# Where output blocks stand in the attention loop, which engine sums them, and the order of work behind the loop

### Which function is being tuned?

```
mod = silu(c) @ wmod                      # sa, ca, ga, sb, cb, gb, each 512 wide
h   = layernorm(x) * (1 + ca) + sa
q, k, v = h @ dequant(qw_q), h @ dequant(qw_k), h @ dequant(qw_v)   # 32 query heads, 8 key/value heads of 128
q, k = rope(q), rope(k)                   # q*cos + rotate_half(q)*sin
attn = softmax(causal(q k^T / sqrt(128)))
x   = x + ga * ((attn v) @ dequant(qw_o))
h   = layernorm(x) * (1 + cb) + sb
x   = x + gb * ((silu(h Wg) * (h Wu)) Wd)
# dequant(w) = (w - 8) * scale, one scale for 128 rows of a column
```

### What does the change do?

1. *Blocks* (`block_slots`). In units 0 to 3 the two blocks stay in tiles 2 and 3, but are taken by ACT and POOL; unit 3's block of tile 2 moves from KV to PROJ. In units 4 to 7 the six blocks, so far 2, 0, 2, 2 in the four tiles, become 1, 1, 2, 2, and in tile 3 the PROJ block comes ahead of the CTX block. The last unit has 0, 2, 0, 1 for 0, 1, 0, 2; group 7's unit 5 has two in each tile as before. Blocks left for the end change engine.
2. *Value matmuls* (`pv_parts`). Where the unit before is a wide one, the second part of its left half moves from tile 0 to tile 1, save for the last two units.
3. *Query* (ACT). The first part of a query is taken out at the end of tile 0 where the quarter is early, else in tile 1 as before.
4. *Behind the loop*. PE: the last unit's value matmuls at once behind the last transposes, then the blocks. DVE: remainder of the last tile, statistics, scaling of the last context, first tokens one by one between the block sums. ACT: context parts ahead of the blocks' copies. POOL: the gates' copies behind the last-but-one context. Nothing is computed otherwise.

```
 def block_slots(g, u, t):
-    if g + 1 < NKV and u < HPG:
-        return {2: [("KV", "DVE")], 3: [("CTX", "DVE")]}.get(t, [])
     if u < HPG:
-        return {2: [("PROJ", "DVE")], 3: [("CTX", "DVE")]}.get(t, [])
+        spare = "KV" if g + 1 < NKV and u + 1 < HPG else "PROJ"
+        return {2: [(spare, "ACT")], 3: [("CTX", "ACT")]}.get(t, [])
     if g + 1 == NKV and u == UNITS - 1:
-        return {1: [("PROJ", "DVE")], 3: [("CTX", "DVE"), ("PROJ", "DVE")]}.get(t, [])
-    if t == 1:
-        return [("PROJ", "DVE"), ("PROJ", "DVE")] if g + 1 == NKV and u == UNITS - 3 else []
-    return [("CTX" if t == 3 else "PROJ", "DVE"), ("PROJ", "DVE")]
+        return {1: [("PROJ", "DVE")] * 2, 3: [("PROJ", "DVE")]}.get(t, [])
+    if t == 3:
+        return [("PROJ", "DVE"), ("CTX", "DVE")]
+    more = t == 2 or (g + 1 == NKV and u == UNITS - 3)
+    return [("PROJ", "DVE")] * (2 if more else 1)
...
-    blocks += [(number, "DVE" if number % 2 else "ACT") for number in range(first, NBLOCKS)]
+    blocks += [(number, "ACT" if number % 2 else "DVE") for number in range(first, NBLOCKS)]
...
-TAIL_BANK = (7, 3, 7, 3, 7, 4, 5, 7, 4, 5, 7, 4, 6)
+TAIL_BANK = (7, 3, 4, 5, 7, 3, 4, 5, 7, 4, 5, 6, 7)
...
+            if half == TPB and unit + 2 < NU:
+                return {0: left[:1], 1: left[1:], 2: right}.get(t, [])
+            return {first: left, 2: right}.get(t, [])
...
# ACT, in a tile
-                if t == 1 and unit + AHEAD_Q < NU:
+                if t == 1 and unit + AHEAD_Q < NU and not early_query(n - 1):
                     q_first_part(unit + AHEAD_Q, PROJ)
...
                 if t == 0 and unit + 1 < NU:
                     q_hi(unit + 1)
+                if t == 0 and unit + AHEAD_Q < NU and early_query(n):
+                    q_first_part(unit + AHEAD_Q, PROJ)
...
# ACT, behind the loop
             turn(NT - 2)
...
+            turn(NT - 1)
             ctx_hi_part(NU - 2)
+            r_copy(NU - 1)
             act.wait_ge(n2_var, 1)
             act.activation(ln_std[:, 0:TPB], ln_var[:, 0:TPB], ACT.Sqrt).then_inc(n2_std, 1)
-            turn(NT - 1)
-            tail_copies(range(TAIL_BLOCK, TAIL_BLOCK + 2))
-            r_copy(NU - 1)
-            tail_copies(range(TAIL_BLOCK + 2, NBLOCKS - KT))
             ctx_hi_part(NU - 1)
+            tail_copies(range(TAIL_BLOCK, NBLOCKS - KT))
...
# DVE, behind the loop
-            second_stats(2)
-            second_stats(3)
+            turn(NT - 1)
+            for i in range(TPB):
+                second_stats(i)
...
-            turn(NT - 1)
-            tail_sums(range(TAIL_BLOCK, TAIL_BLOCK + 2))
-            tokens_first()
-            tail_sums(range(TAIL_BLOCK + 2, NBLOCKS - 2 * KT))
             ctx_scale(NU - 1)
-            tail_sums(range(NBLOCKS - 2 * KT, NBLOCKS - KT))
-            piece_z(0)
+            tokens_root()
+            first_tokens(0)
...
+            first_tokens(1)
+            tail_sums(range(TAIL_BLOCK, TAIL_BLOCK + 3))
+            first_tokens(2)
+            tail_sums(range(TAIL_BLOCK + 3, TAIL_BLOCK + 5))
+            first_tokens(3)
+            tail_sums(range(TAIL_BLOCK + 5, NBLOCKS - KT))
+            piece_z(0)
...
# PE, in a tile and behind the loop
+                between = len(parts) > 1 and len(blocks) > 1
                 for k, (side, j0, j1) in enumerate(parts):
-                    if k and len(blocks) > 1:
+                    if k and between:
                         out_block_at(n, blocks[0][0], blocks[0][1])
...
             turn(NT - 1)
-            for k in range(TAIL_BLOCK, TAIL_BLOCK + 2):
-                tail_block(k)
+            times_v(NU - 1, 0, 0, 6)
             turn_recips(NU - 1)
-            for k in range(TAIL_BLOCK + 2, NBLOCKS - 2 * KT):
-                tail_block(k)
-            times_v(NU - 1, 0, 0, 6)
             times_v(NU - 1, 1, 0, 8)
-            for k in range(NBLOCKS - 2 * KT, NBLOCKS - KT):
+            for k in range(TAIL_BLOCK, NBLOCKS - KT):
                 tail_block(k)
```

More of the change, by code:

```diff
@@ L423, in pv_parts @@
             first = 0 if unit % UNITS else 1
-            return {first: [(0, 0, half - 1), (0, half - 1, 2 * half - 2)], 2: [(1, 0, half), (1, half, 2 * half)]}.get(t, [])
+            left, right = [(0, 0, half - 1), (0, half - 1, 2 * half - 2)], [(1, 0, half), (1, half, 2 * half)]
+            if half == TPB and unit + 2 < NU:
+                return {0: left[:1], 1: left[1:], 2: right}.get(t, [])
+            return {first: left, 2: right}.get(t, [])
         def wait_q_part(eng, w, kt):
@@ L710, in _ @@
                         residual(3)
-                        pool.wait_ge(q_roped, NU)
-                        for j, gate in enumerate((gate_a, gate_b)):
-                            pool.tensor_copy(gates[:, j, :], gate).then_inc(gates_copied, 1)
             ctx_scale(NU - 2)
             ctx_lo_part(NU - 2)
+            pool.wait_ge(q_roped, NU)
+            for j, gate in enumerate((gate_a, gate_b)):
+                pool.tensor_copy(gates[:, j, :], gate).then_inc(gates_copied, 1)
             for k, _, engine in BLOCKS_AT[NT - 1]:
@@ L867, in _ @@
             turn(NT - 2)
-            for k, bank, engine in BLOCKS_AT[NT - 1]:
-                if engine == "ACT":
-                    block_copy(k, BANKS[bank])
+            turn(NT - 1)
             ctx_hi_part(NU - 2)
+            r_copy(NU - 1)
             act.wait_ge(n2_var, 1)
             act.activation(ln_std[:, 0:TPB], ln_var[:, 0:TPB], ACT.Sqrt).then_inc(n2_std, 1)
-            turn(NT - 1)
-            tail_copies(range(TAIL_BLOCK, TAIL_BLOCK + 2))
-            r_copy(NU - 1)
-            tail_copies(range(TAIL_BLOCK + 2, NBLOCKS - KT))
             ctx_hi_part(NU - 1)
+            tail_copies(range(TAIL_BLOCK, NBLOCKS - KT))
             for n in range(KT):
@@ L1048, in mod2_work, with tokens_root @@
                     column_values()
[L1049 to L1053, removed]
+            def tokens_root():
                 half = slice(0, TPB)
@@ L1066, in tokens_first, with first_tokens @@
                 dve.tensor_tensor(rstd, rstd, fix, ALU.mult).then_inc(n2_rstd, 1)
+            def first_tokens(i):
                 dve.wait_ge(n2_rstd, 5)
-                for i in range(TPB):
-                    dve.tensor_scalar(xn_first[i], acc[:, i, :], ln_mv[:, i, 0:1], ln_rstd[:, i:i + 1],
-                                      ALU.subtract, ALU.mult).then_inc(n2_xn, 1)
+                dve.tensor_scalar(xn_first[i], acc[:, i, :], ln_mv[:, i, 0:1], ln_rstd[:, i:i + 1],
+                                  ALU.subtract, ALU.mult).then_inc(n2_xn, 1)
             def piece_z(n):
@@ L1226, in _ @@
             piece_z(3)
+            tail_sums(range(NBLOCKS - KT, NBLOCKS))
             piece_lo(dve, 3, n2_lo_odd)
-            tail_sums(range(NBLOCKS - KT, NBLOCKS))
             for i in (0, 2):
@@ L1481, in _ @@
                     turn_values(g, u)
-                for k, bank, _ in blocks[1 if parts and len(blocks) > 1 else 0:]:
+                for k, bank, _ in blocks[1 if between else 0:]:
                     out_block_at(n, k, bank)
@@ L1504, in _ @@
                 if n == 3:
-                    wait_block_read(pe, TAIL_BLOCK + 3)
+                    wait_block_read(pe, TAIL_BLOCK + 5)
                 for i in range(TPB):
```

### What did one profiled run look like?

The page is one execution under the profiler, slowest core; times in us unless marked ns, Lnnn a source line. Parts: engine busy times, 40 slices in busy tenths (PEclk is TensorE's granted clock), DMA queues, the critical chain, the costliest instruction groups (busy, mean ns, idle before and its releaser), DMA issues. The chain is left out here.

```text
span 1326.0 us, 19659 instructions
## 1 busy us (share of the span) xinstructions
PE 1152.6 (87%) x6624; PEld 951.0 (72%) x6624; DVE 995.4 (75%) x1676; ACT 607.7 (46%) x1324; POOL 624.7 (47%) x476
## 2 busy tenths in 40 slices
PE   3688999799979997999799979998988698699997
PEld 2467777677767776777677767776776577578786
DVE  6878779777977797779777977797789778654444
ACT  2356456445644564456445644564445355324121
POOL 2667447544755475537553755365445433411100
PEclk9789999999999999999999999999999799899999
DMA  5222112211221122112111221122123110122222
GB/s 199 64 73 89 49 41 73 64 48 41 73 64 49 40 71 64 51 40 71 60 54 40 69 61 56 41 58 61 51 88 112 48 54 11 56 72 71 72 72 87
DMA packets 46270, 84.80 MB, mean 64 GB/s; under 512 B 7308, under 2 KB 7564, under 8 KB 46172
## 3 DMA queue, kind: packets, MB, share of 16 engines
q1 hardware_dynamic: 46172, 83.55, 20.9%
HBM read 60.33 MB, written 2.23 MB: 47 GB/s over the span
## 5 line engine op out<-in xcount | busy, mean ns | idle before, releaser
L769 ACT CAST pT_hi<-ps 128x512 fp32r<-128x512 f32 (+3 forms) x384 | 172.1, 483 | 346.8 <-PE ps L1275 346.2
L892 DVE SCALAR_TENSOR_TENSOR acc<-ps,s_cols,acc 128x512 f32<-128x512 f32 x250 | 183.9, 747 | 120.2 <-PE ps L1349 120.2
L774 ACT ACTIVATE probs<-ps,neg_max 128x256 f32<-128x256 f32 (+7 forms) x256 | 192.3, 751 | 98.6 <-DVE neg_max L950 97.0
L945 DVE TENSOR_TENSOR pT_lo<-ps,pT_hi 128x512 fp32r<-128x512 f32 (+3 forms) x384 | 200.9, 551 | 31.3 <-ACT pT_hi L769 26.6
L950 DVE TENSOR_REDUCE neg_max<-ps 128x1 f32<-128x256 f32 (+7 forms) x256 | 190.2, 743 | 21.9 <-PE ps L1266 21.7
L1314 PE MATMUL ps<-pT_hi,v_hi 128*128 128x256 f32 x640 | 193.2, 302 | 3.0 <-DVE acc L892 1.8
L1316 PE MATMUL ps<-pT_hi,v_lo 128*128 128x256 f32 x640 | 182.0, 284 | 0.0
L1315 PE MATMUL ps<-pT_lo,v_hi 128*128 128x256 f32 x640 | 181.8, 284 | 0.0
L1275 PE MATMUL ps<-ident,probs 128*128 128x128 f32 x1152 | 169.7, 275 | 1.1 <-DVE pT_lo L945 1.0
L1238 PE MATMUL ps<-hT_hi,wq 128*128 128x512 f32 x256 | 122.6, 479 | 48.9 <-DVE acc L892 19.2
L1348 PE MATMUL ps<-ctx_hi,wo 128*128 128x512 f32 x256 | 115.8, 453 | 54.3 <-ACT q_raw L742 40.9
(11 more groups left out here) (193 smaller groups left out, 2390.4 us busy)
## 6 DMA issues: line engine op xcount, KB each, us to landing
w_int<-in_wjobs SPq DMA_DIRECT2D x80, 256.0 KB, 2.5
gates<-q_raw SPq DMA_DIRECT2D x128, 128.0 KB, 2.3
z<-r_scratch SPq DMA_DIRECT2D x63, 256.0 KB, 3.4
raw<-in_ffn SPq DMA_DIRECT2D x28, 384.0 KB, 2.9
k_sined<-k_raw SPq DMA_DIRECT2D x32, 128.0 KB, 2.3
pT_hi_place<-in_x SPq DMA_DIRECT2D x3, 1024.0 KB, 10.1
out<-acc SPq DMA_DIRECT2D x8, 256.0 KB, 3.3
ctx_hi_place<-in_wmod SPq DMA_DIRECT2D x1, 1024.0 KB, 5.4
```

Of the source, the lines that this page charges most:

```text
L769: act.copy(turned_parts(n, j0, nj)[0], chunk_view(n, c, nj)).then_inc(turn_hi, 1)
L774: act.activation(probs_view(n), scores_view(n), ACT.Exp, bias=neg_max[:, n % 2:n % 2 + 1], scale=-1.0, accum_out=row_sum[:, unit % 2, t:t ...
L892: dve.scalar_tensor_tensor(out=out_sums(k), in0=bank, scalar=out_scale(k), in1=out_sums(k), op0=ALU.mult, op1=ALU.add).then_inc(block_summ ...
L945: dve.tensor_tensor(lo, chunk_view(n, c, nj), f32(hi), ALU.subtract).then_inc(turn_lo, 1)
```

### What were the times without the change?

| | |
|---|---|
| median of 3 runs | 1330.39 us (1326.76, 1330.39, 1331.08) |
| profiled execution | 1327.86 us, span 1326.0 us |
| PE busy | 1152.6 us (87% of the span), 6624 matmuls |
| PE weight loads | 951.0 us (72%) |
| DVE busy | 995.4 us (75%) |
| ACT busy | 607.7 us (46%) |
| POOL busy | 624.7 us (47%) |
| granted TensorE clock | 0.967 of full speed |

### What did the forecast say?

Late units were taken as PE with holes, early ones as PE and DVE together. Savings of 44.4 (six groups), 4.5, 3.0 and 6.0 sum to 57.9, from 1327.86 to 1270 us; range 1246 to 1300, about 8 in 10.

### What happened to the run time?

Run time went down by 3.8%.

The changed kernel takes 1278.86 us (median of 4 runs, 1276.45 to 1280.21), the kernel before on the same chip 1330.01 (1326.76 to 1331.08): ratio 0.9617, 95% interval 0.9593 to 0.9641, 51 us less.

A forecast was written before the change was run, and what follows sets the result against it.

The forecast's parts named there:

- Units 5 to 7: Late units of each group: early copy and moved blocks save 1.5 us per unit, 4.5 for three; bounds 0.7 and 2.3 per unit.
- The 0.3 for tile 3: Units 5 to 7, tile 3: the PROJ block, now first, has 1.37 us ahead against 1.67, so 0.3 short.
- Units 3 and 4: Per group: 1.3 + 2.3 - 1.5 + 0.8 = 2.9 us saved, bounds 0.5 and 5.5.
- The 1.5 us hole in unit 4's second tile: Unit 4, tile 1: the moved block has about 1.1 us ahead against 1.7 to 2.35, so 1.5 added.
- the half of the clock's loss that I took back: Unit 4: of about 1.6 us lost to a granted clock of 0.92, half, 0.8, comes back.
- Units 0 to 3, blocks off DVE: Block sums moved from DVE to ACT and POOL: 0 gained per group beyond unit 3's wait, bounds -2 and +1.4.
- The meetings, set aside in the sum: POOL additions and two-SBUF-input DVE instructions excluding each other: 1.2 us lost per group, 1277 us in the end; not counted.
- Group 0: First group, with blocks only from its unit 4 on: 4.5 us saved.
- Last group: Unit 4's wait gone (2.5), DVE relieved of sums (2.0), two PROJ blocks in unit 7 (1.5 lost): 3.0 us saved.
- Behind the loop: Stretch after the loop: 8.3 us from waits and clock, 6.0 kept; bounds 0 and 11; clock above 0.9.
- The sign for a wrong forecast: The forecast is wrong if units 5 to 7 stay above 20 or ACT's waits for POOL grow to several us per group.
- POOL sets the pace: Rival, units 1 to 4: POOL and DVE hold each other up, 11.2 us lost per group, 1337 us; chance 0.06.

The follow-up runs named there:

- e3: Changed kernel with ACT's first copy of a query always in the second tile, behind its exponential, as before: 36.2 us more than the changed kernel.
- e4: Changed kernel with the whole left half of the value matmuls in the first tile of units 5 to 7, as before: 15.2 us more.
- e2: Changed kernel with the two blocks of units 0 to 3 summed by DVE again, same tiles and banks: 24.5 us less than the changed kernel.
- e7: e2 plus three small moves of value matmuls (unit 4, last group's unit 5) and of the last unit's blocks (0, 1, 0, 2): 1250.0 us.
- e1: Changed loop with the work behind the loop as before (change 4 undone): 2.9 us more than the changed kernel.

### Why was the prediction right, and where it was not?

The forecast of 1270 was 9 us under the time; the sum of 57.9 stands against 47.65 in the span. By its terms (forecast, measured):

- *Units 5 to 7*: 4.5 per group, 5.8. Right in mechanism: e3 puts 1.46 per unit on the early copy, e4 0.6 on the moved matmuls. The 0.3 for tile 3 came as 0.29, and 0.33 stands in tile 2; tile 1, for which I had left 0.2, has no wait.
- *Units 3 and 4*: 2.9, 2.1. The 1.5 us hole in unit 4's second tile came as 1.86, and the half of the clock's loss that I took back did not come in four of six groups. Of the 2.3 that I put on unit 4's early copy, e3 shows 1.2 in the two groups where the clock holds and none in the other four. I gave DVE's lateness as 1.7 to 2.35 with L923 up to 1.78 in it, as a size of that product; e2 shows that 0.93 of the hole is L923 meeting POOL, which does not happen there with the blocks on DVE.
- *Units 0 to 3, blocks off DVE*: 0, bounds -2 and +1.4. **This is the step that failed.** Against the kernel before, units 0 to 2 lose 1.6 per group, just inside the bounds; but the offload's whole price, the changed kernel against e2, is 4.3 per group (122.55 against 126.83; 2.9 and 3.2 in the two groups whose clock holds in unit 4), 24.5 us in all, and 2.35 of the 4.3 stands in unit 4, where no term had it as the offload's price. I had compared sums of work with the stretch, and concluded that six sums' absence leaves room. The room is 0.42 us in unit 1 and as much in unit 2, the time behind the products (5.30 for 5.72, 4.70 for 5.12); the products end 1.16 and 1.40 later than in e2. They are links of a chain within one tile (product, minimum, exponential), and what L927 waits inside itself, 1.09 us, the tile waits too. Over the six middle groups L927 takes 13.0 us more in sum than in e2 and L923 7.1, 3.4 per group. POOL's work in units 1 to 3 was mis-sized too, 33.2 us for 37.2: five additions fall there, not seven, and three other instructions moved out.
- *The meetings, set aside in the sum.* The 1.2 per group that I had worked out for them was too little, for the same reason; that its 1277 would have been within 2 us of the time is luck, as the price is 24.5 us and not 7. The Trainium skill ("SBUF — State Buffer", section "Who interferes with whom") says that a DVE instruction with two SBUF inputs contends with a GpSimd instruction that reads SBUF. The runs agree: L927's median is 1767 ns in the changed kernel and 682 in e2 (below).
- *Group 0*: 4.5, 5.7. *Last group*: +3.0, -3.1. Its unit 2 rose from 12.17 to 16.39, where DVE's sums for the modulation (L974, L977) meet POOL: L974 takes 1.52 us for 0.47 in e2, L977 up to 1.78 for 0.74, and the fourth exponential comes 2.8 us later; the rest, 1.5, is behind it, in a unit whose clock is 0.79. e2 has 12.16 there. The two PROJ blocks in a row in unit 7 cost 2.4, more than the 1.5 that I gave, and the same happened in unit 5, which I had not counted (e7).
- *Behind the loop*: 6.0, 4.8 (e1: about 3 by the order alone). The clock there is 0.83, not above 0.9, with PE's waits of 3.2 and 5.4 us still in the stretch. The 3.2 is for a block sum, a wait of 1.78 before that I had said would fall away.

The 0.6 that is left came in the feed-forward part. The offload's price in units 0 to 2 of the six groups (1.6 each) and in the last group's unit 2 (4.2) is 14 us, more than the whole shortfall of 10; the extra gain of units 5 to 7 (1.3 per group) hid part of it, so it is luck in part that the time lies as near to the forecast as it does. Of the signs named beforehand, units 1 to 3 should have come near 33.5 us and POOL over 35; they came to 36.1 and 33.2. The sign for a wrong forecast, ACT's waits for POOL, went from 0.6 to only 2.2 us in most middle groups: that sign looks at idle times, and the loss stood in durations. The rival "POOL sets the pace" had the right engine and the wrong sign for the whole: it did not need 1.57 us per POOL instruction, only the meetings.

### What carries over to other kernels?

Test each part of a change that mixes several: here all but one gave 74 us together (e2) and that one took 24.5 back, and the sum looked like a success. Before work is moved from DVE to POOL, look at what kind of DVE instruction it leaves and what it joins: the block sum that left had one input in PSUM and never waited for POOL, the addition that replaced it made POOL late for all that DVE shares with it. Look at durations, not only at idle times: an instruction of one form that takes 0.68 us in one place and 1.77 in another is a wait that no list of waits shows.

### What did the runs show of the hardware?

DVE's products with two SBUF inputs and POOL's run one after the other; the price stands in the duration. L927, 16 times, shortest, median and longest in ns, in the changed kernel and in e2, and DVE's block sum, which has one large input in PSUM, in the changed kernel (115 of its 193 ran for over 0.2 us beside a POOL instruction, and none took longer than 754 ns):

```profile
L927 DVE TENSOR_TENSOR k_raw<-k_raw,cosT x16: 678/1767/1772, 39.1 to 846.5; 128x512 f32<-128x512 f32 x16
```

```profile
L927 DVE TENSOR_TENSOR k_raw<-k_raw,cosT x16: 677/682/1184, 39.2 to 826.2; 128x512 f32<-128x512 f32 x16
```

```profile
L893 DVE SCALAR_TENSOR_TENSOR acc<-ps,s_cols,acc x193: 732/743/754, 125.0 to 1099.5; 128x512 f32<-128x512 f32 x193
```

The clock does not fall behind every hole of one length. In the changed kernel a hole of 1.86 us in group 4's unit 4 is followed by 5 us at 0.67 of full speed (between the two levels of 2.4 and 1.2 GHz), one of 1.85 us in group 3's unit 4 by 1.00:

```profile
619.40:624.60 5.20, 5.20 (x21) 3.98 (x22) 3.22 (x5) 0.82 (x3) 4.96 (x5) 0.67 0.18 41
494.00:499.50 5.50, 5.42 (x31) 4.34 (x31) 4.76 (x8) 2.37 (x6) 5.26 (x5) 1.00 0.19 58
```

Those two units take 18.79 and 17.38 us, so 1.4 us hang on it, and it fell in four of the six middle groups and not in the other two of one execution. In e1, whose loop is the same, two of the six units 4 take 18.8 us or more and four 17.2 to 17.4. What decides it these runs do not show.
